# VectorE's long SBUF operations of a graph kernel, made in pieces ahead of the dense stage

### Which function is being tuned?

```python
def reference(x, src, dst, W, b):              # x 6250x128 f32, W 128x256
    h = jnp.maximum(_layernorm(x, axis=-1), 0.0)
    x_i, x_j = h[dst], h[src]
    feat = jnp.concatenate([x_i, x_j - x_i], axis=-1)
    msg = feat @ W.T + b
    out = jax.ops.segment_max(msg, dst, num_segments=x.shape[0])
    return x + jnp.where(jnp.isfinite(out), out, 0.0)
```

### What does the change do?

Operations over whole lists are cut along the list or element axis so that most pieces have at most 616 elements (or 1,232 where `2 * MOST_AT_ONCE` stands; `in_parts` exists already). The running sum is made in four pieces, each starting from the last element of the one before, with a wait between them; its result is now stored as float instead of integer. Two semaphores count to 2 instead of 1. The planned pieces of `second_words` go from four to seven, their costs from 13.2 to 13.3 us in all.

```diff
--- before.py
+++ after.py
@@ -103,7 +103,7 @@
     pieces = [("lists", 11.0, 2.2), ("check", 1.1, 1.5), ("check", 1.9, 1.5), ("check", 1.9, 1.5)]
     pieces += [("sort", 1.42, 1.5)] * 21 + [("tiles", 2.3, 1.7)]
     pieces += [("flags", cost, 1.8) for cost in (2.05, 2.6, 2.5, 2.5, 1.4)]
-    pieces += [("words", cost, 1.8) for cost in (6.0, 3.0, 1.2, 3.0)]
+    pieces += [("words", cost, 1.8) for cost in (3.5, 1.2, 1.2, 1.2, 3.0, 1.2, 3.0)]
     trees = 0
     for i in range(stages(1)):
         long = i < stages(1) - 3
@@ -291,7 +291,7 @@
         z_of_second = PARTS[1][1] - PARTS[1][0]
         loser_bits = e1[1][:, 0:KS * (z_of_second + 1)].rearrange("p (k j) -> p k j", k=KS)[:, :, 0:z_of_second]
         rows_f = rows[:, :, :].rearrange("p t d -> p (t d)")
-        second_shift = ohs[:, 0:2416].bitcast(I32)
+        second_shift = ohs[:, 0:2416]
         words = [[rows_f[:, i * 1024:(i + 1) * 1024].bitcast(I32) for i in range(3)],
                  [ohs[:, 4832:7248].bitcast(I32), ohs[:, 7264:9680].bitcast(I32), ohs[:, 2416:4832].bitcast(I32)]]
         rowsF = hT[:, :].rearrange("p (j d) -> p j d", d=D)
@@ -587,7 +587,7 @@
 
             def distances(g):
                 if g == 0:
-                    act.wait_ge(k2_ready, 1)
+                    act.wait_ge(k2_ready, 2)
                 if g >= 2:
                     act.wait_ge(y_free, g - 1)
                 a, z = batches[g]
@@ -603,12 +603,12 @@
 
             a, z, _ = PARTS[1]
             numbers, at = words[1][1], LEFT + (z - a) * KS
-            act.wait_ge(k2_ready, 1)
+            act.wait_ge(k2_ready, 2)
             for j in range(a, z):
                 last = nc.scalar.activation(numbers[:, LEFT + (j - a) * KS:LEFT + (j - a + 1) * KS], S1[:, :, j], ACT.Identity,
                                             bias=j_bias[:, j:j + 1])
             last.then_inc(numbers_ready, 1)
-            act.wait_ge(losers_known, 1)
+            act.wait_ge(losers_known, 2)
             nc.scalar.activation(picks[1][:, LEFT:at].rearrange("p (j k) -> p j k", k=KS),
                                  loser_bits.rearrange("p k j -> p j k"), ACT.Identity, bias=one_step[:, 0:1],
                                  scale=-float(1 << SHIFT_AT)).then_inc(stays_ready, 1)
@@ -997,7 +997,8 @@
             def check():
 
                 dve.wait_ge(chk_in, 32)
-                then(V.tensor_copy(chk[0:chk_p, :], chk_i[0:chk_p, :]))
+                for u, v in in_parts(0, chk_w + 1):
+                    then(V.tensor_copy(chk[0:chk_p, u:v], chk_i[0:chk_p, u:v]))
                 yield
                 settled()
                 gap = chk_i[0:chk_p, 0:chk_w].bitcast(F32)
@@ -1016,15 +1017,21 @@
             def lists(h):
                 a, z, q = columns(h)
                 dve.wait_ge(list_in[h], 16 * (z - a))
-                then(V.tensor_tensor(S1[:, :, a:q], iota_f[:, 0:KS, None].to_broadcast([P, KS, q - a]),
-                                     deg[:, None, a:q].to_broadcast([P, KS, q - a]), ALU.is_ge))
-                settled()
-                then(V.scalar_tensor_tensor(S0[:, :, a:z], S1[:, :, a:z], float(PAD),
-                                            L[:, a:z, :].rearrange("p j k -> p k j"), ALU.mult, ALU.max))
-                settled()
-                then(V.tensor_tensor(S1[:, :, a:z], S0[:, :, a:z], nid[:, None, a:z].to_broadcast([P, KS, z - a]), ALU.is_equal))
-                settled()
-                then(V.scalar_tensor_tensor(S0[:, :, a:z], S1[:, :, a:z], float(IS_SELF), S0[:, :, a:z], ALU.mult, ALU.add))
+                for u, v in in_parts(0, KS, MOST_AT_ONCE // (q - a)):
+                    then(V.tensor_tensor(S1[:, u:v, a:q], iota_f[:, u:v, None].to_broadcast([P, v - u, q - a]),
+                                         deg[:, None, a:q].to_broadcast([P, v - u, q - a]), ALU.is_ge))
+                settled()
+                for u, v in in_parts(0, KS, MOST_AT_ONCE // (z - a)):
+                    then(V.scalar_tensor_tensor(S0[:, u:v, a:z], S1[:, u:v, a:z], float(PAD),
+                                                L[:, a:z, :].rearrange("p j k -> p k j")[:, u:v, :], ALU.mult, ALU.max))
+                settled()
+                for u, v in in_parts(0, KS, 2 * MOST_AT_ONCE // (z - a)):
+                    then(V.tensor_tensor(S1[:, u:v, a:z], S0[:, u:v, a:z], nid[:, None, a:z].to_broadcast([P, v - u, z - a]),
+                                         ALU.is_equal))
+                settled()
+                for u, v in in_parts(0, KS, MOST_AT_ONCE // (z - a)):
+                    then(V.scalar_tensor_tensor(S0[:, u:v, a:z], S1[:, u:v, a:z], float(IS_SELF), S0[:, u:v, a:z],
+                                                ALU.mult, ALU.add))
                 settled()
 
             def merges():
@@ -1063,8 +1070,9 @@
                 tiles_of = S0[:, 0:KM, :]
                 then(V.tensor_scalar(tiles_of, S1[:, 0:KM, :], 0x3f80, None, ALU.bitwise_and))
                 settled()
-                V.tensor_tensor(k2[:, :, :], S1[:, 0:KM, :], tiles_of, ALU.add).then_inc(k2_ready, 1)
-                dve.wait_ge(k2_ready, 1)
+                for u, v in ((0, KM // 2), (KM // 2, KM)):
+                    V.tensor_tensor(k2[:, u:v, :], S1[:, u:v, :], tiles_of[:, u:v, :], ALU.add).then_inc(k2_ready, 1)
+                dve.wait_ge(k2_ready, 2)
 
             def loser_flags(h):
                 a, z, q = columns(h)
@@ -1077,7 +1085,8 @@
                 then(V.scalar_tensor_tensor(std[:, a:z], S1[:, 0, a:z], 0.0, twice_mean[:, a:z], ALU.is_ge, ALU.mult,
                                             accum_out=flags[:, 9 + h:10 + h]))
                 then(V.tensor_scalar(J, S, 7, None, ALU.logical_shift_right))
-                then(V.tensor_tensor(ne[:, 1:KS, :], S[:, 1:KS, :], S[:, 0:KS - 1, :], ALU.not_equal))
+                for u, v in in_parts(1, KS, 2 * MOST_AT_ONCE // n):
+                    then(V.tensor_tensor(ne[:, u:v, :], S[:, u:v, :], S[:, u - 1:v - 1, :], ALU.not_equal))
                 yield
                 then(V.memset(ne[:, 0:1, :], 1))
                 then(V.memset(eq[:, 0:1, :], 0))
@@ -1089,8 +1098,9 @@
                 at = PARTS[0][2] * h
                 far = fresh[:, at:at + o * n // 2].bitcast(I16).rearrange("p (k j) -> p k j", k=o)
                 then(V.tensor_tensor(eq[:, 1:u, :], J[:, 1:u, :], J[:, 0:u - 1, :], ALU.is_equal))
-                then(V.tensor_tensor(eq[:, u:KM, :], J[:, u - 1:KM - 1, :], under[:, u:KM, None].to_broadcast([P, KM - u, n]),
-                                     ALU.max))
+                for c, e in in_parts(u, KM, 2 * MOST_AT_ONCE // n):
+                    then(V.tensor_tensor(eq[:, c:e, :], J[:, c - 1:e - 1, :], under[:, c:e, None].to_broadcast([P, e - c, n]),
+                                         ALU.max))
                 then(V.tensor_scalar(eq[:, KM:KS, :], S[:, KM:KS, :], 8000.0, None, ALU.is_lt))
                 then(V.tensor_tensor(far, J[:, 0:o, :], over[:, 0:o, None].to_broadcast([P, o, n]), ALU.is_gt))
                 yield
@@ -1102,12 +1112,14 @@
                 then(V.tensor_scalar(J, S, P - 1, None, ALU.bitwise_and))
                 yield
                 settled()
-                then(V.scalar_tensor_tensor(eq, J, float(P - 1), eq, ALU.is_equal, ALU.max))
+                for u, v in in_parts(0, KS, MOST_AT_ONCE // n):
+                    then(V.scalar_tensor_tensor(eq[:, u:v, :], J[:, u:v, :], float(P - 1), eq[:, u:v, :], ALU.is_equal, ALU.max))
                 yield
                 settled()
                 real = z - a
                 if h:
-                    V.tensor_tensor(loser_bits, loser_bits, ne[:, :, 0:real], ALU.mult).then_inc(losers_known, 1)
+                    for u, v in in_parts(0, KS, 2 * MOST_AT_ONCE // real):
+                        V.tensor_tensor(loser_bits[:, u:v, :], loser_bits[:, u:v, :], ne[:, u:v, 0:real], ALU.mult).then_inc(losers_known, 1)
                     yield
                     return
                 lin = picks[h][:, LEFT * h:LEFT * h + real * KS].rearrange("p (j k) -> p k j", k=KS)
@@ -1161,9 +1173,12 @@
                 then(V.tensor_scalar(cnt[:, 0:n], iota_f[:, 1:n + 1], float(KS), float(LEFT), ALU.mult, ALU.add))
                 dve.wait_ge(stays_ready, 1)
                 settled()
-                then(V.tensor_tensor_scan(shift, stays, minus_one[:, 0:1].to_broadcast([P, at]), 0.0, ALU.add, ALU.max))
-                yield
-                settled()
+                for u, v in in_parts(0, at):
+                    so_far = shift[:, u - 1:u] if u else 0.0
+                    then(V.tensor_tensor_scan(shift[:, u:v], stays[:, u:v], minus_one[:, 0:1].to_broadcast([P, v - u]), so_far,
+                                              ALU.add, ALU.max))
+                    yield
+                    settled()
                 for u, v in in_parts(0, at):
                     then(V.scalar_tensor_tensor(word[:, u:v], stays[:, u:v], 0.0, shift[:, u:v], ALU.is_equal, ALU.mult))
```

### What did one profiled run look like?

How to read it: one execution, slowest core, us unless ns; L and a number is a source line. 1 busy time by engine, 2 the same in 40 slices (tenths; PEclk the granted TensorE clock), 3 DMA queues, 4 the chain that set the end, 5 groups by cost and what they waited for, 6 DMA issues and landing times.

```text
span 862.8 us, 7972 instructions
## 1 busy us (share of the span) xinstructions
PE 545.2 (63%) x2442; PEld 264.6 (31%) x2442; DVE 772.8 (90%) x1225; ACT 422.5 (49%) x279; POOL 619.8 (72%) x630
## 2 busy tenths in 40 slices
PE   1565898000003686666767677888888888888860
PEld 1553466000001232222323232333333333333340
DVE  6989999989897989899898999899999998898884
ACT  3785313340283556575656869555565555750000
POOL 1577287888777777677777777777777777777774
PEclk9999999555556989889888888999999999999985
DMA  8961013323636555555656556555555566543236
GB/s 255 216 154 24 10 27 95 92 61 89 207 82 200 179 167 139 168 145 170 170 139 171 148 171 167 180 184 188 176 175 176 176 193 199 182 134 83 77 101 206
DMA packets 114693, 126.74 MB, mean 147 GB/s; under 512 B 19542, under 2 KB 96836, under 8 KB 114379
## 3 DMA queue, kind: packets, MB, share of 16 engines
q1 hardware_dynamic: 95090, 86.33, 33.2%
q0 software_dynamic: 19376, 38.94, 17.2%
q10 hardware_dynamic: 184, 0.96, 0.3%
HBM read 86.43 MB, written 40.57 MB: 147 GB/s over the span
## 4 chain that ended last, share of the span: by engine, by line
DVE 36%; PE 18%; issue 18%; POOL 9%; DMA 6%; POOLq 0%; DVEq 0%
PE ps L862 18%; DVE acc L1311 15%; DVE maxima L1255 10%; POOL rows L739 8%; DMA rows<-near_table,idx 6%; DVE hT L1264 2%; DVE sorts_mem L1059 1%; POOL hT L718 1%; DVE ohs L1217 1%; DVE sorts_mem L1058 1%; DVE ohs L1212 1%; DVE hT L1278 1%; DVE hT L1269 1%; DMA hT<-running_max,end_row 0%; DVE sorts_mem L1022 0%
## 5 line engine op out<-in xcount | busy, mean ns | idle before, releaser
L739 POOL DMA_INDIRECT rows<-near_table,idx x503 | 518.7, 1031 | 180.5 <-issue 135.0
L1311 DVE TENSOR_TENSOR acc<-ps,acc 128x1924 f32<-128x1924 f32 x196 | 344.1, 1780 | 36.5 <-PE ps L862 36.3
L862 PE MATMUL ps<-ohs,near 128*128 128x481 fp8e3 x1404 | 319.4, 381 | 87.2 <-DVE acc L1311 78.1
L601 ACT ACTIVATE ohs<-ohs,spike 128x6272 fp8e3<-128x6272 uint8 x36 | 197.8, 5513 | 73.8 <-DMA ohs<-winners 73.8
L862 PEld LDWEIGHTS ps<-ohs,near 128*128 128x128 bf16 x1404 | 133.9, 100 | 272.7 <-DVE acc L1311 101.2
L1255 DVE SCALAR_TENSOR_TENSOR maxima<-maxima,fresh,rows 128x128 f32<-128x128 f32 x503 | 177.2, 352 | 20.4 <-DMA rows<-near_table,idx 6.8
L596 ACT ACTIVATE hT<-k,off 128x1600 bf16<-128x1600 int16 (+6 forms) x49 | 65.9, 1392 | 151.8 <-DVE hT L1269 151.8
L862 PE MATMUL ps<-sorts_mem,near 128*128 128x481 fp8e3 x507 | 117.0, 386 | 29.9 <-DVE acc L1311 26.7
L601 ACT ACTIVATE sorts_mem<-sorts_mem,spike 128x6272 fp8e3<-128x6272 uint8 x13 | 71.7, 5514 | 27.9 <-DMA sorts_mem<-winners 27.9
L850 PE MATMUL ps<-flags,ones 128*128 128x11 f32 x2 | 0.6, 362 | 125.0 <-DVE spare L1289 125.0
L862 PEld LDWEIGHTS ps<-sorts_mem,near 128*128 128x128 bf16 x507 | 49.4, 102 | 97.2 <-DVE acc L1311 33.0
(11 more groups left out here) (183 smaller groups left out, 433.7 us busy)
## 6 DMA issues: line engine op xcount, KB each, us to landing
running_max<-maxima SPq DMA_DIRECT2D x63, 512.0 KB, 3.6
ohs<-winners SPq DMA_DIRECT2D x36, 784.0 KB, 6.5
sorts_mem<-winners SPq DMA_DIRECT2D x13, 784.0 KB, 6.6
rows<-near_table,idx POOLq DMA_INDIRECT x503
acc<-in_x SPq DMA_DIRECT2D x6, 512.0 KB, 7.9
near_table<-acc SPq DMA_DIRECT2D x12, 256.0 KB
base<-in_x SPq DMA_DIRECT2D x1, 2744.0 KB
out_x<-hT SPq DMA_DIRECT2D x12, 224.0 KB
```

The lines of the kernel that those rows point to most:

```text
L601: nc.scalar.activation(oh[t % OHS], oh_bytes[t % OHS], ACT.Abs_reciprocal_sqrt, bias=spike[:, 0:1], scale=float(SPIKE), saturate=False).th ...
L739: nc.gpsimd.indirect_dma_start(rows[:, n % (SLOTS * GATHERS), :], None, near_table[:, :], bass.IndirectOffsetOnAxis(idx[:, n:n + 1], 0)).t ...
L862: last = nc.tensor.matmul(bank(4 * (n % 2) + c - UNITS[r][0])[:, 0:CHUNK], near[:, t, part, :], oh[t % OHS][:, at:at + CHUNK], start=part ...
L1311: V.tensor_tensor(into, found[:, 0:z - a, 0:CHUNK], into, ALU.max).then_inc(max_done, 1)
```

### What were the times without the change?

| what | value |
|---|---|
| time, median of 3 runs | 865.08 us (861.89 to 865.5) |
| the profiled execution: time, span | 864.47 us, 862.8 us |
| DVE busy, instructions | 772.8 us (90%), 1225 |
| POOL busy, instructions | 619.8 us (72%), 630 |
| PE busy | 545.2 us (63%) |
| ACT busy | 422.5 us (49%) |
| dense maxima on DVE (L1311), 196 | 344.1 us |
| chain steps on DVE (L1255), 503 | 177.2 us |
| gathers on POOL (L739), 503 | 518.7 us, median 944 ns, longest 4915 ns |

### What did the forecast say?

The prediction took VectorE, nearly never idle behind 107 us, as the bound: 865.1 + 2.4 us of added fixed costs - 3.5 us of row waits = 864.0 us, range 859.5 to 867.8, with TensorE waits staying.

### Faster or slower?

Change in run time: -1.2%.

The changed kernel took 854.57 us (median, 851.91 to 855.55) beside 865.06 us for the kernel before: a ratio of 0.988, 95% interval 0.985 to 0.992. It is about 10 us faster, where 864.0 us had been forecast. The profiled execution took 851.91 us with a span of 850.3 us. Two single executions are compared in what follows, 12.5 us apart by their spans; the one of the kernel before, at 864.47 us, lies near the slow end of that kernel's runs (856.4 to 865.6 us over all chips).

A forecast was written before the change was run, and what follows sets the result against it.

The forecast's parts named there:

- GpSimd stands still beside long operations: Second part: gathers stall beside VectorE's list operations (2.91 and 3.67 us), and the same must happen beside the 4.81 us scan.
- 5 to 6 us of GpSimd's time are recovered: Lists and scan: half of the time held by two list operations (2.0 + 2.7), the scan (some 4) and smaller ones.
- 26 fixed costs are 2.4 us on VectorE: Ahead of the dense rounds: 26 added instructions at 0.08 us plus 3 x 0.1 us lengthen VectorE's path by 2.4 us.
- Waits for rows shrink by 3.5 us: VectorE's waits for gathered rows, 6.8 us in all with 3.3 in one wait: 3.5 us counted as saved.
- At the tail the last gathers wait for chain steps, so a lead is not paid out: Behind the last dense round: GpSimd's last gathers wait for chain steps, so being earlier gains nothing there.

The follow-up runs named there:

- the plan alone: Kernel before with seven planned pieces of the second part's words instead of four, running sum whole, so only chain-step places change: ratio 0.996.
- the sum cut alone: Kernel before with the running sum in four pieces, float result and seven planned pieces; list and flag operations whole: ratio 0.991.
- the smaller cuts undone: Changed kernel with check conversion, equality ahead of the sort, two flag operations, loser bits and k2 whole again (8 instructions fewer): ratio 0.988.
- the sum cut with the old plan: Kernel before with the running sum in four pieces, but one planned piece behind all four, chain-step plan unchanged: ratio 0.995.
- the two kernels with 11 in place of 15 chain steps behind the last round: Planned gather costs lowered, putting chain steps earlier: on the kernel with the smaller cuts undone 0.990, on the kernel before 0.9995.

### Why the forecast of nearly no change was wrong: the lead of GpSimd reached the end

**The main cause.** The kernel became faster by 1.2% (ratio 0.988, 0.985 to 0.992; a second measurement gave 0.992, 0.988 to 0.995) because GpSimd's gathers got 13.7 us ahead by the 64th of 503 and kept this lead to the last, which ended at 822.1 us in place of 837.2. With all cuts kept and the lead taken away by one added wait ahead of gather 65, the gain was gone: 1.005 of before. Before, the end hung on that last gather. The chain of waits of the kernel before, from 828 us to its end (start, duration, what), shows it:

```profile
828.11 0.36 DVE maxima L1255
828.47 0.29 issue
828.76 0.94 POOL rows L739
829.71 0.30 issue
830.01 0.94 POOL rows L739
...
836.25 0.94 POOL rows L739
837.19 0.30 issue
837.50 1.22 POOL hT L718
...
851.85 4.18 DMA hT<-running_max,end_row
856.11 0.70 DVE hT L1368
```

From 828.8 us on it is GpSimd alone, a gather every 1.25 to 1.5 us: seven for rows and twelve for the final maxima, then the landing of the twelfth and VectorE's join. In the changed kernel the same view shows VectorE's own operations and its short gaps between them:

```profile
818.20 1.09 DVE acc L1326
...
824.38 0.69 DVE hT L1383
...
841.41 0.69 DVE hT L1383
```

Two terms describe the ends of ten of the fourteen traces. The span ends 25.6 to 25.9 us behind the last gather where GpSimd is late (before 25.6, the plan alone 25.7, the sum cut alone 25.9, the lists cut alone 25.7, the sum whole with its constant in PSUM 25.8, GpSimd held at gather 65 25.8, held at gather 401 25.9). It ends 28.9 us behind the last dense round where GpSimd is early (28.9 in the changed kernel, 28.9 with the smaller cuts undone, 29.0 with the sum's constant in PSUM besides). The later of the two counts: before, 837.2 + 25.6 = 862.8; changed, 821.4 + 28.9 = 850.3. Four traces lie off these figures: the sum cut with the old plan ended 25.0 us behind its last gather, the second run of the changed kernel 28.5 behind its last dense round, and the two kernels with 11 in place of 15 chain steps behind the last round 23.8 and 24.6 behind it.

**"GpSimd stands still beside long operations": right for those it named, wrong as a rule.** Beside VectorE operations of 2.49 and 3.93 us two gathers took 2.91 and 3.67 us, beside the running sum of 4.81 us one took 4.92; undisturbed one takes 0.94. But with the sum whole and its constant second input moved from SBUF to PSUM, gathers ran beside it at 0.95 us, and the kernel took 0.995 of before. The trace of the kernel before had shown it already: its dense maxima take up to 2.2 us, with one input in PSUM, and all 245 gathers that begin beside one took 0.95 us or less. For example:

```profile
603.72 2.16 DVE L1311 TENSOR_TENSOR acc<-ps,acc 128x1924 f32<-128x1924 f32 x1 [0.43 <-PE ps L862]
603.89 0.95 POOL L739 DMA_INDIRECT rows<-near_table,idx  x1 [0.30 <-issue]
```

**"5 to 6 us of GpSimd's time are recovered": less than half of the real size.** This term was a guess of half of what three operations and some smaller ones held, and it was 13.7 us. The lists alone cut gave 5.8 us, the sum cut with the new plan of chain steps 5.6, and the rest is put down to the flags: with the smaller cuts whole again, half of them in the flags, the lead was 11.8 us. The plan was a part not foreseen as a gain: alone it gave 2.7 us, because a gather that had stood 3.24 us beside four back-to-back operations got through before them.

**"26 fixed costs are 2.4 us on VectorE": right.** In the changed kernel VectorE starts an operation near the end of the words of the second part (it writes `cnt`) at 198.70 us in place of 195.46; it had begun this stage 0.5 us earlier and done one more group of four chain steps (1.42 us net), so the cuts cost 3.24 + 0.5 - 1.42 = 2.3 us, for the 22 of the 26 that lie in this stage (the forecast had counted 20). With the cuts kept and the lead taken away by a wait the kernel took 1.005 of before (1.003 to 1.007): without the lead the cuts are a loss.

**"Waits for rows shrink by 3.5 us": right in kind, too small.** All 6.8 us went: 3.3 us in one wait ahead of the dense rounds, 2.0 in two during them and 1.5 in one behind them. By the first of these the first dense round still ended 0.9 us earlier in spite of the cuts.

**"At the tail the last gathers wait for chain steps, so a lead is not paid out": wrong, and this step decided the forecast.** It rested on one row, a gather at 828.76 us whose idle time before it, 0.30 us, is put down to a chain step. But 0.30 us is also the gap before every gather that waits for nothing. GpSimd was not waiting; it was running behind, and its lag was the tail: from 699 us to its last gather no gap was longer than 0.31 us. That the lead matters at the end was shown by taking it away late: with a wait at gather 401, ahead of the last 103, the kernel lost all of its gain and took 1.005 of before (1.002 to 1.008); its last gather ended at 839.6 us, 2.4 later than before the change, so the wait took a little more than the lead. Of the 12.5 us of span the stretch behind the last dense round gave 6.1 (35.0 to 28.9 us), where the forecast had put nothing. The waits of VectorE in the kernel before had a hint that the forecast passed over: 6.5 us for the final gathers, and that wait can end only if GpSimd is earlier.

**What stays open.** The other 6.4 us came by the end of the last dense round: 0.9 at its start, 2.0 from waits for rows during the rounds, 2.8 from fewer waits for TensorE (36.3 to 33.5 us). That last part isn't explained, and 0.7 us isn't accounted for. On a second run of the changed kernel the last dense round ended at 823.8 instead of 821.4 us and the waits for TensorE were 36.5 us, as long as before, so differences of 2 to 3 us in that stretch can't be read from single traces. The kernel before was profiled once, in an execution near the slow end of its runs; by the medians the change is worth 10.5 us, and 7.1 us in the second measurement, beside the 12.5 us of the two spans.

### What carries over to other kernels?

- An engine whose gaps are all its smallest gap (here 0.30 us before each of GpSimd's last gathers) is not waiting but behind. Before saying that its gain is lost, follow the chain back from the end and ask which engine fills it.
- Beside gathers issued by GpSimd, look at VectorE's long operations with two SBUF inputs. Cutting them cost some 0.1 us of VectorE's time a piece; moving the small constant input of the running sum to PSUM left it at 4.80 us and let the gathers through wholly. For the list operations this was not tried.
- When one lead feeds two limits, compute both ends (here last gather + 25.7, last dense round + 28.9). The gain stops where the second takes over, and more cuts bring nothing: undoing six of the cuts left the span at 850.2 us.

### What did the runs show of the hardware that was not expected?

- A VectorE running sum over 2,232 elements with both inputs in SBUF held a gather for 4.92 us; the same sum, 4.80 us long, with its constant in PSUM held none (0.94 to 0.95 us each). Nor did the dense maxima of up to 2.2 us, with one input in PSUM, hold any of the 245 gathers begun beside them (0.95 us or less each).
- Pieces don't release a gather at every boundary. Beside the four pieces of the strided list operation (L1025, 4.15 us in all) one gather still took 2.73 us, after another had got through in 1.51, and beside four already separate operations (2.69 us in all) one took 3.24 us; beside the running sum's pieces, which wait for one another, the gathers took 2.03, 1.11 and 1.11 us. Waits between the pieces aren't needed for a gather to get through: with other places of the chain steps one took 1.46 us beside the same four operations. Whether they make it surer was not tried.
